# Sparse and windowed attention with a gated feed-forward: selection of eight scores ahead of the exponentials, and another use of three PSUM banks

### What does this kernel compute?

```python
# queries q: 16 heads, 128 wide; ck, cv: 256 compressed keys and values (4 rows each), shared by all heads
sc = einsum('bhsd,bcd->bhsc', q, ck) * scale
sc = where(causal, sc, NEG)                      # NEG = -1e30
tv, ti = top_k(sc, 8)
sel = (tv > NEG / 2)
e = exp(tv - max(tv)) * sel
pw = e / maximum(e.sum(-1), 1e-9)
ctx_sparse = einsum('bhsk,bhskd->bhsd', pw, cv[ti])
# local attention: each 128 queries see 256 keys, of which a band of 128 is kept
pl = softmax(where(band, einsum('bhcqd,bhckd->bhcqk', q, lk) * scale, NEG))
ctx_local = einsum('bhcqk,bhckd->bhcqd', pl, lv)
s = ((ctx_sparse + ctx_local) * 0.5) @ Wo + bo
out = x + s * silu(W2 @ fwht(silu(W1 @ xn) * (W3 @ xn)))
```

### What does the change do?

The marked scores (1e30 in the place of the eight that were kept) become `(marked - 1e30) + score` on VectorE, which leaves the kept scores and about -1e30 elsewhere; the exponential on ScalarE then reads that tile from SBUF and sums as it goes. The product of mark and exponential on VectorE goes, and so does the tile `es`. The scores' bank is given back by VectorE. The local exponential is now the first of the two. Of the four banks, one serves turned probabilities and two serve contexts.

```diff
-        T = [bank("turn0"), bank("turn1")]
-        X = bank("context")
+        T = bank("turn")
+        X = [bank("context0"), bank("context1")]

 # exps(m), ScalarE
                 act.wait_ge(max_done, m + 1)
-                act.activation(es[:, i, 0:ns], SC[i][:, 0:ns], EXP, bias=nm[:, i, 0:1],
-                               scale=rq[:, q % QB, h:h + 1]).then_inc(scores_used, 1)
                 act.activation(prob[:, h, C:W], sloc[:, i, :], EXP, bias=nm[:, i, 1:2],
                                scale=rq[:, q % QB, h:h + 1], accum_out=den[:, i, 1:2]).then_inc(exp_done, 1)
+                act.wait_ge(scores_used, m + 1)
+                act.activation(prob[:, h, 0:ns], marked[:, i, 0:ns], EXP, bias=nm[:, i, 0:1],
+                               scale=rq[:, q % QB, h:h + 1], accum_out=den[:, i, 0:1]).then_inc(exp_done, 1)
 # turned_rows(m), ScalarE
-                act.activation(pt[:, i, 0:cols], T[i][:, 0:cols], ACT.Copy).then_inc(pt_ready, 1)
+                act.activation(pt[:, i, 0:cols], T[:, 0:cols], ACT.Copy).then_inc(pt_ready, 1)

 # context(q), VectorE
-                dve.tensor_tensor(ctx_f[:, q % 2, :, :], X[:, :].rearrange("p (h s) -> p h s", h=HG),
+                dve.tensor_tensor(ctx_f[:, q % 2, :, :], X[q % 2][:, :].rearrange("p (h s) -> p h s", h=HG),
 # top8(m) is cut in two, VectorE
                 dve.max(st[:, i, 0:TOPK], SC[i][:, 0:ns]).then_inc(top8_done, 1)
+            def locmax(m):
+                (q, g, t, h), i = split_tile(m), m % 2
+                if m >= 2:
+                    dve.wait_ge(exp_done, 2 * m - 2)
                 dve.tensor_tensor_reduce(sloc[:, i, :], SC[i][:, C:W], mask_l[:, int(t == 2), :],
                                          1.0, -3.0e38, ALU.add, ALU.max, st[:, i, 8:9]).then_inc(locmax_done, 1)
 # mark(m)
-                dve.match_replace(marked[:, i, 0:ns], st[:, i, 0:TOPK], SC[i][:, 0:ns], PICKED)
+                dve.match_replace(marked[:, i, 0:ns], st[:, i, 0:TOPK], SC[i][:, 0:ns], PICKED).then_inc(marked_done, 1)

-            def select(m):
-                (_, _, t, h), i = split_tile(m), m % 2
-                ns = sparse_cols(t)
-                dve.wait_ge(exp_done, m + 1)
-                dve.scalar_tensor_tensor(prob[:, h, 0:ns], marked[:, i, 0:ns], 0.5 * PICKED, es[:, i, 0:ns],
-                                         ALU.is_ge, ALU.mult, accum_out=den[:, i, 0:1]).then_inc(sum_sel, 1)
+            def pick(m):
+                i = m % 2
+                ns = sparse_cols(split_tile(m)[2])
+                dve.wait_ge(marked_done, m + 1)
+                dve.scalar_tensor_tensor(marked[:, i, 0:ns], marked[:, i, 0:ns], -PICKED, SC[i][:, 0:ns],
+                                         ALU.add, ALU.add).then_inc(scores_used, 1)
 # guard(m)
-                dve.wait_ge(sum_sel, m + 1)
+                dve.wait_ge(exp_done, 2 * m + 2)

 # VectorE's loop
-                if sel:
-                    select(m - LAG_SEL)
                 if new:
                     top8(m)
                 if sel:
                     guard(m - LAG_SEL)
                 if new:
+                    locmax(m)
                     mark(m)
                 if sel:
                     factors(m - LAG_SEL)
                 if new:
                     shift(m)
+                    pick(m)

 # turn(m), TensorE
-                if m >= 2:
-                    pe.wait_ge(pt_ready, m - 1)
+                if m >= 1:
+                    pe.wait_ge(pt_ready, m)
-                    ins = pe.matmul(T[i][:, n * P:n * P + P], prob[:, h, b * P:b * P + P], ident, start=(n == 0),
+                    ins = pe.matmul(T[:, n * P:n * P + P], prob[:, h, b * P:b * P + P], ident, start=(n == 0),
 # values(m), TensorE
-                if q and h == 0:
-                    pe.wait_ge(ctx_done, q)
+                if q >= 2 and h == 0:
+                    pe.wait_ge(ctx_done, q - 1)
-                    ins = pe.matmul(X[:, h * P:h * P + P], v, pt[:, i, cols], start=(n == 0),
+                    ins = pe.matmul(X[q % 2][:, h * P:h * P + P], v, pt[:, i, cols], start=(n == 0),
```

More of the change, by code:

```diff
@@ L237, in program @@
         marked = sb("marked", [P, 2, C], F32)
-        es = sb("es", [P, 2, C], F32)
         st = sb("st", [P, 2, 10], F32)
@@ L313, in program @@
             sem("exp_done"))
-        sum_sel, den_done, sel_done, p_ready, turned, pt_ready, pv_done, ctx_done = (
-            sem("sum_sel"), sem("den_done"), sem("sel_done"), sem("p_ready"), sem("turned"), sem("pt_ready"),
+        marked_done, den_done, sel_done, p_ready, turned, pt_ready, pv_done, ctx_done = (
+            sem("marked_done"), sem("den_done"), sem("sel_done"), sem("p_ready"), sem("turned"), sem("pt_ready"),
             sem("pv_done"), sem("ctx_done"))
@@ L343, in program @@
         GROUPS = ((3, 4, 5, 6, 7), (0, 1, 2))
-        QUERY_BANK = (T[1], X)
+        QUERY_BANK = (X[1], X[0])
         def key_rows_bank(n):
-            return (T[0][:, 0:KC * P].rearrange("p (k r) -> p k r", k=KC), slice(0, KC), slice(W, KVR)) if n == KC else \
+            return (T[:, 0:KC * P].rearrange("p (k r) -> p k r", k=KC), slice(0, KC), slice(W, KVR)) if n == KC else \
                 (SC[n][:, :], n, slice(0, W))
@@ L703, in copy_entries @@
                 act.wait_ge(ent_done, 2)
-                act.activation(c_ent[:, :, :].rearrange("p k c -> p (k c)"), T[1][:, :],
+                act.activation(c_ent[:, :, :].rearrange("p k c -> p (k c)"), X[1][:, :],
                                ACT.Copy).then_inc(ent_copied, 1)
@@ L718, in compressed_high @@
                 act.wait_ge(ck_turned, 1)
-                act.activation(ckh[:, :], T[0][:, 0:C], ACT.Copy).then_inc(ckh_done, 1)
+                act.activation(ckh[:, :], T[:, 0:C], ACT.Copy).then_inc(ckh_done, 1)
             def compressed_values():
                 act.wait_ge(cv_turned, 1)
-                act.activation(cvf[:, :, :], X[:, 0:C].rearrange("p (e d) -> p e d", e=ET),
+                act.activation(cvf[:, :, :], X[0][:, 0:C].rearrange("p (e d) -> p e d", e=ET),
                                ACT.Copy).then_inc(cv_done, 1)
@@ L929, in logits_less_maxima @@
                 dve.wait_ge(lt_done, 1)
-                dve.tensor_scalar(c_lw[:, :, :].rearrange("c r t -> c (r t)"), X[0:CT, LG], par("bcmp", slice(0, CT)),
+                dve.tensor_scalar(c_lw[:, :, :].rearrange("c r t -> c (r t)"), X[0][0:CT, LG], par("bcmp", slice(0, CT)),
                                   None, ALU.add).then_inc(c_step, 1)
@@ L948, in block_diagonal @@
                 dve.wait_ge(wt_done, 1)
-                dve.tensor_tensor(c_bd[:, :, :], X[:, WT].rearrange("p (t o) -> p t o", o=1).broadcast_to([P, NT, CT]),
+                dve.tensor_tensor(c_bd[:, :, :], X[0][:, WT].rearrange("p (t o) -> p t o", o=1).broadcast_to([P, NT, CT]),
                                   cst("group").rearrange("p (o c) -> p o c", o=1).broadcast_to([P, NT, CT]),
@@ L981, in compressed_low @@
                 dve.wait_ge(ckh_done, 1)
-                dve.tensor_tensor(ckl[:, :], T[0][:, 0:C], ckh[:, :], ALU.subtract).then_inc(comp_done, 1)
+                dve.tensor_tensor(ckl[:, :], T[:, 0:C], ckh[:, :], ALU.subtract).then_inc(comp_done, 1)
             def hidden(n):
@@ L1156, in turn @@
             def turn(m):
-                h, i = m % HG, m % 2
+                h = m % HG
                 pe.wait_ge(p_ready, m + 1)
                 pe.wait_ge(psc_ready, m + 1)
-                if m >= 2:
-                    pe.wait_ge(pt_ready, m - 1)
+                if m >= 1:
+                    pe.wait_ge(pt_ready, m)
                 blocks = [*range(CHUNKS[split_tile(m)[2]]), C // P, C // P + 1]
                 for n, b in enumerate(blocks):
-                    ins = pe.matmul(T[i][:, n * P:n * P + P], prob[:, h, b * P:b * P + P], ident, start=(n == 0),
+                    ins = pe.matmul(T[:, n * P:n * P + P], prob[:, h, b * P:b * P + P], ident, start=(n == 0),
                                     stop=(n == len(blocks) - 1), is_transpose=True)
@@ L1194, in key_rows @@
                 for k in range(KC):
-                    ins = pe.transpose(T[0][:, k * P:k * P + P], xrow[:, NT - 1, k * P:k * P + P], ident)
+                    ins = pe.transpose(T[:, k * P:k * P + P], xrow[:, NT - 1, k * P:k * P + P], ident)
                 ins.then_inc(xt_done, 1)
@@ L1212, in turn_logits @@
                 for r in range(RATIO):
-                    ins = pe.matmul(X[0:CT, r * NT:r * NT + NT], cs[:, CS["ident"][0] + r:CS["ident"][1]:RATIO],
+                    ins = pe.matmul(X[0][0:CT, r * NT:r * NT + NT], cs[:, CS["ident"][0] + r:CS["ident"][1]:RATIO],
                                     c_lg[:, :], start=True, stop=True)
@@ L1220, in weights_by_row @@
                 for r in range(RATIO):
-                    ins = pe.matmul(X[:, WT], c_spread[:, r * P:r * P + P], c_lw[:, r, :], start=(r == 0),
+                    ins = pe.matmul(X[0][:, WT], c_spread[:, r * P:r * P + P], c_lw[:, r, :], start=(r == 0),
```

(6 more changed lines are left out.)

### Where does the old version spend its time?

The page is one execution under the profiler, slowest core; times in us unless marked ns, Lnnn a source line. Parts: engine busy times, 40 slices in busy tenths (PEclk is TensorE's granted clock), DMA queues, the critical chain, the costliest instruction groups (busy, mean ns, idle before and its releaser), DMA issues.

```text
span 342.8 us, 6838 instructions; the slowest of 8 cores (337.6 to 342.8 us)
## 1 busy us (share of the span) xinstructions
PE 309.2 (90%) x2110; PEld 249.4 (73%) x2110; DVE 252.8 (74%) x880; ACT 229.4 (67%) x610; POOL 205.3 (60%) x271
## 2 busy tenths in 40 slices
PE   8298977979999999997897989889989999999874
PEld 8287854657788887876785767568868787988763
DVE  0878456789896959597989999968699768564541
ACT  1244536689797869694876678849887667774650
POOL 2227534998956654756898889875777535232130
PEclk9789899999999999999998999999999999999999
DMA  5995260203200200144002000210000000000000
GB/s 143 293 320 185 63 226 20 63 32 93 63 0 3 62 2 0 33 116 163 2 2 62 0 3 0 61 64 0 4 3 0 2 0 3 1 2 15 3 15 31
DMA packets 6563, 18.43 MB, mean 54 GB/s; under 512 B 608, under 2 KB 2784, under 8 KB 6016
## 3 DMA queue, kind: packets, MB, share of 16 engines
q1 hardware_dynamic: 6528, 18.00, 16.9%
HBM read 17.47 MB, written 0.52 MB: 53 GB/s over the span
## 4 chain that ended last, share of the span: by engine, by line
PE 63%; DVE 19%; ACT 8%; issue 5%; DMA 2%; POOL 1%; DVEq 0%; ACTq 0%; POOLq 0%
PE proj L1099 13%; PE context L1183 11%; PE proj L1308 8%; PE proj L1287 6%; PE score L1099 6%; PE turn L1166 5%; PE proj L1298 4%; PE proj L1136 3%; DVE prob L874 3%; DMA wof<-x 2%; DVE ss L819 2%; DVE den L880 2%; ACT pt L673 2%; DVE ctx_f L841 1%; DVE nm L867 1%
## 5 line engine op out<-in xcount | busy, mean ns | idle before, releaser
L470 POOL TENSOR_SCALAR prob<-prob,rden 128x256 f32<-128x256 f32 x64 | 31.3, 489 | 78.4 <-DVE rden L884 72.1
L445 POOL TENSOR_TENSOR rot<-y,tabc 128x512 f32<-128x512 f32 x36 | 46.0, 1278 | 28.0 <-DVE y L814 21.4
L673 ACT ACTIVATE pt<-turn 128x512 f32<-128x512 f32 (+1 forms) x64 | 34.6, 541 | 39.2 <-PE turn L1166 39.2
L1183 PEld LDWEIGHTS context<-pt,cvf 128*128 128x128 f32 x192 | 29.3, 190 | 19.6 <-issue 8.8
L1183 PE MATMUL context<-pt,cvf 128*128 128x128 f32 x192 | 33.3, 283 | 10.1 <-DVE ctx_f L841 7.3
L874 DVE SCALAR_TENSOR_TENSOR prob<-marked,es 128x224 f32<-128x224 f32 (+3 forms) x64 | 40.4, 632 | 0.0
L1183 PE MATMUL context<-pt,vf 128*128 128x128 f32 x256 | 39.0, 275 | 0.0
L624 ACT ACTIVATE prob<-sloc,nm,rq 128x256 f32<-128x256 f32 x64 | 38.2, 597 | 0.0
L1166 PE MATMUL turn<-cs,prob 128*128 128x128 f32 x224 | 34.9, 273 | 0.0
L430 POOL TENSOR_TENSOR wcl<-wst,wch 128x512 f16<-128x512 f32 x24 | 28.5, 1193 | 9.7 <-ACT wch L563 9.7
L1183 PEld LDWEIGHTS context<-pt,vf 128*128 128x128 f32 x256 | 33.7, 192 | 0.0
(11 more groups left out here) (154 smaller groups left out, 845.5 us busy)
## 6 DMA issues: line engine op xcount, KB each, us to landing
wst<-wqkv SPq DMA_DIRECT2D x12, 512.0 KB, 3.7
qkb_in<-qkb SPq DMA_DIRECT2D x8, 256.0 KB, 3.5
wof<-wo SPq DMA_DIRECT2D x1, 2048.0 KB, 8.3
stage<-w1t SPq DMA_DIRECT2D x1, 1024.0 KB, 14.9
stage<-w3t SPq DMA_DIRECT2D x1, 1024.0 KB, 16.6
stage<-w2t SPq DMA_DIRECT2D x1, 1024.0 KB, 5.3
wof<-x SPq DMA_DIRECT2D x1, 640.0 KB, 8.2
w2f<-tables SPq DMA_DIRECT2D x1, 528.0 KB, 13.6
```

The source lines that it names most:

```text
L445: pool.tensor_tensor(to, of, over_heads(tabc[:, tab, :]), ALU.mult).then_inc(rot_parts, 1)
L470: pool.tensor_scalar(prob[:, h, C:W], prob[:, h, C:W], rden[:, h, 1:2], 1.0, ALU.mult, ALU.mult).then_inc(p_ready, 1)
L673: act.activation(pt[:, i, 0:cols], T[i][:, 0:cols], ACT.Copy).then_inc(pt_ready, 1)
L1183: ins = pe.matmul(X[:, h * P:h * P + P], v, pt[:, i, cols], start=(n == 0), stop=(n == len(jobs) - 1))
```

### How long did it take before?

| | before |
|---|---|
| median of 3 runs | 344.95 us |
| the profiled execution: its span on the slowest core | 342.8 us |
| spans of the 8 cores | 337.6 to 342.8 us |
| PE busy | 309.2 us (90%) |
| DVE busy | 252.8 us (74%) |
| ACT busy | 229.4 us (67%) |
| POOL busy | 205.3 us (60%) |
| chain that ended last, by engine | PE 63%, DVE 19%, ACT 8%, issue 5% |

### Faster or slower?

Run time went down by 1.1%.

| | before | after |
|---|---|---|
| median of all runs | 344.53 us (4 runs) | 341.04 us (4 runs) |
| ratio of the undisturbed runs, 95% interval | 1 | 0.9892 (0.985 to 0.9934) |
| median of the cores' spans in the profiled execution, by die | 340.0 and 340.3 us | 336.0 and 336.2 us |

The kernel got 1.1% faster, 3.7 us, where 7 us were forecast. Both medians hold an execution in which one die ran at a lower clock; every ratio in this document leaves such executions out.

The account below looks back on a forecast made before the run. VectorE was taken to bound 150 to 225 us and TensorE nearly everything else; 345.0 less 4.7 us for the selection and 2 us for the second context bank gave about 338 us, forecast 338.0, range 332.5 to 343.5.

Parts of the forecast that it names:

- step on what bounds the kernel: From 150 to 225 us VectorE bounds, elsewhere nearly always TensorE; a faster VectorE gains at most 8.6 us and a few elsewhere.
- the term of the sum for the selection: VectorE's pick replaces the select, saving about 390 ns on each of 18 tiles, 7.0 us, of which two thirds count: 4.7 us.
- The reason given for the pick's steady length: On VectorE, the pick reads scores from PSUM like the maximum, so it should take a steady 345 ns.
- The term for the second context bank: Removes TensorE's 7.3 us in six waits for the context bank, mostly in the same idle time, so only 2 us added.
- The two terms set at nothing: The single bank for turned probabilities and ScalarE's second accumulator read were both forecast to cost nothing.
- The single bank for turned probabilities: Costs nothing: the previous tile's values, issued just ahead of the turn, already wait for the same copy.
- a second accumulator: On ScalarE, one more accumulator read of 196 ns per tile, which its two tiles of slack should absorb.
- The strongest way to a slower kernel: Select's whole wait moves to guard and shift, ahead of the exponentials; ScalarE's extra 12.5 us is half exposed: about 352 us.

### Why was the prediction right in its direction and too large in its size?

The main cause of the measured 1.1%: the select, which ran first in every VectorE step and stood there behind GpSimd, is gone. In the kernel before, 37 of the 64 selects took over 0.1 us longer than the shortest of their width, up to 1.8 us and 19.6 us in all, and ended within 0.3 us behind the end of a GpSimd instruction; none of the 64 picks took that much longer. The selection changed alone, with the old banks, took 0.9922 of the time before (0.9898 to 0.9946; 2.7 us less); the banks changed alone took 0.9958 (0.9932 to 0.9985; 1.4 us less). The intervals overlap, so that the selection gave the larger share is likely and not settled.

The prediction's step on what bounds the kernel held in part. It said that from 150 to 225 us VectorE is the limit and that a faster VectorE is worth at most TensorE's idle time there, 8.6 us, and a few us elsewhere. It is VectorE that TensorE waits for, before and after. But what counts is not VectorE's busy time: that fell from 70.1 to 62.7 us in the stretch, and TensorE's idle time only from 8.6 to 7.1 us.

The step that failed is the term of the sum for the selection. It took the pick's price from the maximum (345 ns; measured 329), saved about 390 ns on each of 18 tiles, 7.0 us, took off a third for what would land on the guard, and turned the other 4.7 us of VectorE's time into time of the kernel one for one; the selection alone gave 2.7 us. VectorE's side was not too high: over the whole span the select's 40.4 us became 20.9 us for the pick, 5.3 of these 19.5 us came back at guard and shift (43.8 us before, 49.1 after), and in the stretch VectorE was busy for 7.4 us less, all counted. What it was worth was too high, because most of what TensorE stood for stayed. Guard and shift, two columns each, take up to 2.2 us when GpSimd is at work, and TensorE stood for the projection banks that VectorE frees behind them: 6.3 us of the 7.1. With guard and shift given a shape of six columns that never waited (at most 0.21 us), the same change took 0.9633 of the time before, 12.6 us less, and those waits shrank to 1.3 us. That is some 9 us more than the change gave, but not all of it was missing from the forecast: guard and shift lost 21.1 us above their shortest before the change and 27.0 us after it.

A part of the selection's 2.7 us came through TensorE's clock, which the sum left out. Before, the granted clock fell to 0.50 (1.2 of 2.4 GHz) for 3.4 us between 60 and 300 us on seven of eight cores, on the slowest one from 186.3 us, after TensorE had stood 2.06 us until 185.16 us; with the selection changed alone it did so on none, in the kernel after on three. An estimate from these figures, half of 3.4 us, is up to 1.7 us for a spell; no run holds the clock apart from the waits, so its share stays open.

The reason given for the pick's steady length, its operand in PSUM, was only part of it. With that operand moved to SBUF the mean rose from 327 to 400 ns, not to the select's 632; one execution, 341.86 us, doesn't settle what that cost. That the place right behind the shift, which waits first, did the rest is argued and not shown.

The term for the second context bank, 2 us, measured 1.4 us with the banks changed alone. The 7.3 us of waits for the context did go; with the banks alone, 4.8 us more of TensorE's waits turned up at the projection banks, in the stretch where 5.5 us had gone.

The two terms set at nothing held. The single bank for turned probabilities, which the prediction called free since the values ahead of the turn already wait for the same copy, shows no wait of its own; the waits for that copy came to 1.2 us from 60 to 300 us, against 0.2 us before. ScalarE reads a second accumulator, 190 ns per tile (196 forecast), and is busy for 7.4 us more; the kernel of 331.8 us, with guard and shift in six columns, carries that too, so it doesn't set the end. The strongest way to a slower kernel had the select's whole wait moving to guard and shift with the longer ScalarE step exposed: the wait did move in part (the guard from 343 to 433 ns, from 110 to 290 us), the exposure did not come.

The Trainium skill, SBUF — State Buffer, section "Who interferes with whom", says that VectorE and GpSimd share a pair of ports as an exclusive lock, that an instruction of VectorE with two SBUF inputs contends there with a GpSimd instruction that reads SBUF, and that a `tensor_scalar` can contend in a two-port mode. This case's traces agree for both: the select reached 1.8 us, the pick from SBUF 2.5 us, each at most 0.42 us undisturbed, and guard and shift 2.2 us, undisturbed 0.14 and 0.20 us. The Trainium skill, VectorE: DVE Perf Modes, section "What auto-detection actually checks", ties the two-port mode of a single source in SBUF to outermost dimensions that are both even or equal; the shape of three pairs read and two triples written breaks that, and the trace agrees, at most 159 and 209 ns in 64 of each.

### What carries over to other kernels?

Don't stop at an instruction whose mean is long: look at its minimum and its maximum, and at which other instructions have the same spread, since a part of the wait can move to the next ones in line (here 5.3 of 19.5 us). A VectorE instruction of two columns can cost more than one of 256 when it stands behind GpSimd (here up to 2.2 us against 0.42); ask which instructions of VectorE can meet GpSimd at all, and change all of them, or their shape. An engine's saved busy time is worth only as much as the instructions that others wait for come earlier: here 7.4 us of VectorE's time took 1.5 us off TensorE's idle time.

### What did the runs show of the hardware that was not expected?

A `tensor_scalar` on two fp32 columns in SBUF took up to 2.2 us, and each of the 46 in the kernel after that took over 0.1 us longer than the shortest ended within 0.03 us behind the end of a GpSimd instruction. The same operation on six columns, read as three pairs and written as two triples, took 138 to 209 ns in all 128 cases while GpSimd was as busy as before (201.0 against 201.5 us). The reciprocal on two columns, right ahead of the shift, never waited: 148 to 166 ns over 64 in the kernel after, though at 22 of them a GpSimd instruction was running.
